# Loads of the adjacency matrix issued from one queue, each transfer spanning all 128 partitions

### What is the reference?

```python
def layer(x, adj, W):
    A_hat = adj + eye(8192)
    d = sum(A_hat, axis=1) ** -0.5
    return relu((d[:, None] * A_hat * d[None, :]) @ (x @ W.T))
h = maximum(layernorm(x), 0.0)
x = x + layer(h, adj, L0_gnn_W)
```

### What was edited?

Before, a load was four transfers, one for each quarter of 32 partitions (`q`), each with its four rows `u` for every partition: the source was walked as `r u e` (32, 4, up to 512). SyncE issued two of them and ScalarE two. After, a load is four transfers, one for each `u`, and each fills all 128 partitions with one row: the source is walked as `q r e` or `a r e` (4, 32, up to 512). SyncE issues all four, and the loads of `x` as well. The bytes, the length of one row, the number of transfers and the semaphore counts are the same.

```diff
-    adj_v = adj.rearrange("(a g u r) (q e) -> g a q r u e", a=NQ, g=G, u=SUB, r=Q, q=NQ)
+    adj_v = adj.rearrange("(a g u r) (q e) -> g a u q r e", a=NQ, g=G, u=SUB, r=Q, q=NQ)
+
+    adj_far = adj.rearrange("(a g u r) (q e) -> g q u a r e", a=NQ, g=G, u=SUB, r=Q, q=NQ)
...
-        def load_quadrants(eng, n, quadrants):
+        def load(eng, n):
+
             run, part = loads[n]
             first, past = run.first * P, (run.first + run.width) * P
-            for q in quadrants:
-                a, c = (part, q) if run.kept else (q, part)
-                to = raw[n % RAW][Q * q:Q * (q + 1), 0:SUB * run.width * P].rearrange("r (u e) -> r u e", u=SUB)
-                eng.dma_start(to, adj_v[run.strip, a, c][:, :, first:past]).then_inc(raw_in[n % RAW], 16)
+            for u in range(SUB):
+                if run.kept:
+                    of = adj_v[run.strip, part, u][:, :, first:past]
+                else:
+                    of = adj_far[run.strip, part, u][:, :, first:past]
+                eng.dma_start(rows_of(n)[:, u], of).then_inc(raw_in[n % RAW], 16)
...
                 if e[0] == "fetch":
                     raw_free(sp, e[1])
-                    load_quadrants(sp, e[1], (0, 1))
+                    load(sp, e[1])
                 elif e[0] == "x":
                     if e[1] >= 1:
                         sp.wait_ge(h_ready, e[1])
-                    nodes_in(sp, xg, e[1], x_in, (0, 1))
+                    nodes_in(sp, xg, e[1], x_in, range(NQ))
...
             for e in timeline:
-                if e[0] == "fetch":
-                    raw_free(act, e[1])
-                    load_quadrants(act, e[1], (2, 3))
-                elif e[0] == "x":
-                    if e[1] >= 1:
-                        act.wait_ge(h_ready, e[1])
-                    nodes_in(act, xg, e[1], x_in, (2, 3))
-                elif e[0] == "sum" and e[2] is not None:
+                if e[0] == "sum" and e[2] is not None:
```

### Where does the old version spend its time?

How to read it: one execution, slowest core, us unless ns; L and a number is a source line. 1 busy time by engine, 2 the same in 40 slices (tenths; PEclk the granted TensorE clock), 3 DMA queues, 4 the chain that set the end, 5 groups by cost and what they waited for, 6 DMA issues and landing times. The chain is left out here.

```text
span 1377.1 us, 12645 instructions
## 1 busy us (share of the span) xinstructions
PE 979.8 (71%) x2305; PEld 432.6 (31%) x2305; DVE 655.4 (48%) x982; ACT 735.5 (53%) x2470; POOL 129.4 (9%) x343
## 2 busy tenths in 40 slices
PE   0014054755858788698787867977859999989987
PEld 0001021322323333243333323423324444444443
DVE  0303314363343654666555535545646566675630
ACT  6877887877878887787685445556520000000001
POOL 0101101011010110110110101001001000000001
PEclk9956576878779899899998988988979999999999
DMA  9999999999999999998999698999989999999951
GB/s 276 335 316 272 297 278 295 336 316 261 307 283 289 335 338 290 255 309 228 287 312 229 157 224 193 228 221 208 222 219 256 259 301 290 285 307 285 279 134 54
DMA packets 251359, 363.79 MB, mean 264 GB/s; under 512 B 27920, under 2 KB 107920, under 8 KB 251280
## 3 DMA queue, kind: packets, MB, share of 16 engines
q1 hardware_dynamic: 134928, 185.72, 50.8%
q10 hardware_dynamic: 116352, 177.26, 47.2%
HBM read 358.68 MB, written 4.19 MB: 263 GB/s over the span
## 5 line engine op out<-in xcount | busy, mean ns | idle before, releaser
L711 PE MATMUL acc<-pool,S 128*128 128x512 f32 x2048 | 959.2, 631 | 252.7 <-DVE pool L615 213.1
L615 DVE STREAM_TRANSPOSE pool<-raw 128x512 f32<-128x512 f32 (+3 forms) x760 | 615.5, 866 | 532.0 <-POOL raw L512 219.3
L569 ACT ACTIVATE junk<-raw 128x512 bf16<-128x512 f32 (+3 forms) x1164 | 657.9, 566 | 283.7 <-DMA raw<-adj 172.9
L711 PEld LDWEIGHTS acc<-pool,S 128*128 128x128 f32 x2048 | 412.0, 204 | 777.8 <-issue 737.1
L569 ACT ACTIVATION_READ_ACCUMULATOR junk<-raw 128x1 f32 x1164 | 217.1, 186 | 0.0
L589 ACT ACTIVATE fin<-aux,factor 128x128 f32<-128x128 f32 x64 | 18.3, 368 | 340.7 <-PE aux L732 233.6
L512 POOL TENSOR_TENSOR raw<-raw,ident 128x32 f32<-128x32 f32 x256 | 56.2, 251 | 620.6 <-DMA raw<-adj 620.6
L722 PE MATMUL fold<-near_sum,same_row 128*32 128x4 f32 x128 | 4.1, 189 | 115.6 <-DVE near_sum L654 115.6
L722 PEld LDWEIGHTS fold<-near_sum,same_row 128*32 128x32 f32 x128 | 2.7, 117 | 128.1 <-DVE near_sum L654 125.1
L528 POOL TENSOR_TENSOR factor<-degree,minus_half 128x4 f32<-128x4 f32 x16 | 16.3, 1018 | 229.9 <-DVE degree L660 162.3
L732 PE MATMUL aux<-wT,total 128*128 128x128 f32 x128 | 20.7, 313 | 20.1 <-DVE total L681 14.2
(11 more groups left out here) (20 smaller groups left out, 25.4 us busy)
## 6 DMA issues: line engine op xcount, KB each, us to landing
raw<-adj SPq DMA_DIRECT2D x560, 256.0 KB, 8.8
raw<-adj ACTq DMA_DIRECT2D x560, 256.0 KB, 9.5
raw<-adj SPq DMA_DIRECT2D x72, 192.0 KB, 7.8
raw<-adj ACTq DMA_DIRECT2D x72, 192.0 KB, 9.1
raw<-adj SPq DMA_DIRECT2D x72, 128.0 KB, 6.0
raw<-adj ACTq DMA_DIRECT2D x72, 128.0 KB, 6.8
raw<-adj SPq DMA_DIRECT2D x72, 64.0 KB, 4.1
raw<-adj ACTq DMA_DIRECT2D x72, 64.0 KB, 4.6
```

What stands on the lines that cost most here:

```text
L569: nc.scalar.activation(junk[:, sums % 2, 0:run.width * P], rows_of(n)[:, u], ACT.Copy, accum_out=to).then_inc(act_summed, 1)
L615: last = nc.vector.transpose(to, of)
L711: last = nc.tensor.matmul(acc[s["bank"]][:], S[:, j, t, :], pool_t[:, SUB * home + t].rearrange("p m r -> p (m r)"), start=k == s["begin"] ...
```

### How long did it take before?

| | |
|---|---|
| median of 3 runs | 1377.49 us (1376.86 to 1385.41) |
| profiled execution, own time | 1378.94 us |
| its span | 1377.1 us |
| TensorE matmul busy | 979.8 us, 71% |
| ScalarE busy | 735.5 us, 53% |
| VectorE busy | 655.4 us, 48% |
| GpSimd busy | 129.4 us, 9% |
| DMA packets on SyncE's queue / ScalarE's queue | 185.72 MB / 177.26 MB |
| read from HBM | 358.68 MB, 263 GB/s over the span with the writes |

### Faster or slower?

Slower: a run takes 161.2% more time than it did.

The changed kernel takes 3600.5 us (median of four runs, 3598.63 to 3602.3) against 1377.17 us for the kernel before, measured beside it: a ratio of 2.612, 95% interval 2.600 to 2.624. The forecast was 4,100 us in a range of 3,400 to 4,500.

What follows compares the result with a forecast made beforehand. The prediction took the DMA engines as the bound: some 350 MB on four engines at 86 GB/s make 4,060 us, narrow rows add a few per cent, computing hides, giving 4,100 us, range 3,400 to 4,500.

Steps and rivals of the forecast that it cites:

- The step that decided: Matrix loads: if dealt by outermost dimensions, each transfer lands on the same 4 engines and twelve stand idle.
- the rate of one engine: Matrix loads: 21.6 GB/s per engine, so four move 86 GB/s and some 350 MB take 4,060 us.
- engines that no longer share HBM with twelve others: Matrix loads: the four working engines may run somewhat faster than in the rows; no size given.
- The few per cent for narrow rows: Loads in narrow runs: shorter rows add a few per cent to the 4,060 us.
- Computing hides under the loads: Whole kernel: all computing, at most 980 us on one engine, hides under the 4,060 us of loading.
- One queue suffices: SyncE's issues: four per load at a median of 368 ns are 1.5 us, less than 3 us per 1 MB.
- way to "not slower": Loads dealt by partitions or rows: sixteen engines work, ScalarE regains part of 172.9 us, about 1,350 us; faster 0.07, within 1% 0.05.

### Why was the prediction right?

**The main cause.** The kernel takes 2.61 times as long because each transfer of the matrix runs on 4 of the 16 DMA engines. The changed source is walked as 4 blocks of 32 rows, and the transfer is dealt out by this outermost 4. Three numbers show it: the DMA share in stretches of loading fell from 1.06 to 0.26 while the loads never paused; the 4-byte packets that end an engine's part fell from 27,920 to 9,296, which is 4 for each of 1,552 transfers of the matrix and 16 for each of 193 others; and with 8 blocks of 16 rows instead, from other rows of the matrix but with queue, partitions and row length unchanged, the share was 0.53, the rate 199 to 204 instead of 102 GB/s, and the time 1,905 instead of 3,600 us.

**The step that decided was right.** The prediction said that the deal goes by the outermost dimension, on the same four engines for every load. That they are the same four is borne out by a run in which ScalarE issued half of the changed transfers: two queues gave the same 26.9% of the sixteen engines and 3,604 us. Which four they are, the records don't say. The Trainium skill (DMA: Bandwidth & Descriptors, "Why a DMA increments its semaphore by 16 and not by 1") has the rule, the largest count up to 16 that divides both outermost sizes; the packet counts with 4, 8 and 16 blocks agree with it. They would agree as well with the smaller of the two sizes, up to 16, since 4, 8 and 16 all divide 128.

**The term that was mis-sized: the rate of one engine.** The forecast of 4,100 us was 14% too long. The sum took 21.6 GB/s, a sixteenth of the 345 GB/s before, and came to 4,060 us. Four engines moved 102 GB/s, 25.5 each: 350 MB at 102 GB/s are 3,430 us, and the other 13 MB and the slices below 102 GB/s make it 3,600. The packets show it: 2 KB took a mean of 85 ns on four engines against 118 before. The prediction named one way to it, engines that no longer share HBM with twelve others, and left it out of the sum; only its range, from 3,400 us, had room for it. The runs put most of the gain elsewhere: with all sixteen engines at work on transfers that fill 128 partitions, in a run that loads 128 rows that follow one another, the mean was 92 ns. So some 26 of the 33 ns came with the form of the transfers, and 7 at most with fewer engines. Why the form matters was not tried. The few per cent for narrow rows were small: nearly all of the page's 40 slices lie between 97 and 107 GB/s.

**Computing hides under the loads**, as forecast. The sums' own work is unchanged (657.5 against 657.9 us), while they wait 1466.6 instead of 172.9 us for loads. TensorE was busy for 1046.4 us, more than the 980 forecast, and that hid as well. SyncE's issues of 1.86 us look like a slow queue and are a full one: with ScalarE issuing half of the transfers the time was the same and SyncE's issues took 3.79 us, and with 128 source rows that follow one another the same queue issued in a median of 0.43 us.

**One queue suffices: right for these transfers, not in general.** With sixteen engines and all 128 partitions in each transfer, one queue moved 362 to 376 GB/s, and the kernel took 1,202 us, 0.876 of the kernel before (that run reads other rows of the matrix, so it measures the transfers, and is no ready replacement). With the quarter transfers of the kernel before (four rows for each of 32 partitions), one queue moved only 225 GB/s and the kernel took 1,669 us. So whether one queue suffices depends here on the form of its transfers. The prediction's way to "not slower" was under-sized: it gave 1,350 us for sixteen engines at work, from ScalarE's waits, and missed that each packet gets quicker, 92 instead of 118 ns.

**What stays open.** With a source of 16 blocks of 8 rows, 16 MB apart, the kernel took 1,976 us on sixteen engines, although a 2 KB packet's median was 84 ns; the mean was 152. With 128 rows that follow one another the mean was 92 ns, from the same queue and to the same partitions. The place of the rows in memory has a part in it: within the run with 16 blocks, loads whose rows begin at a multiple of 2 KB moved 183 GB/s, and loads whose rows begin 1 KB past one 279. What makes them slow was not tried, nor why 8 blocks, 32 MB apart, on eight engines don't suffer (mean 86 ns). Why quarters are slow from one queue was not tried further either. The Trainium skill (SBUF — State Buffer, "Door 1: The DMA port swizzle") says that partitions 0 to 31, and 0 to 63 as well, reach only 8 of the 16 ports, with an asymptote of some 218 GB/s; the 225 GB/s of this run lie close to it, a little above. In the kernel before, SyncE filled partitions 0 to 63 while ScalarE filled 64 to 127; that the missing half explains the lower rate is not shown.

### What carries over to other kernels?

Before a transfer is reshaped, compare the outermost dimension of its source with that of its destination: here as many engines worked on a transfer as its source had outermost blocks, 4, 8 or 16, and a source cut into 4 blocks left twelve of sixteen idle. Two numbers of the profile tell it: the DMA share of a stretch that does nothing but load, and the count of packets under 512 bytes over the count of transfers. Transfers that span all partitions were worth having here (92 instead of 118 ns for 2 KB, from one queue, and both read 128 rows that follow one another), but only with a source whose outermost dimension keeps all the engines.

### What did the runs show of the hardware that was not expected?

- One engine moved 25.5 GB/s when four were at work, 25.1 with eight (201 GB/s), and 22.6 to 23.5 with sixteen that fill all partitions from 128 rows that follow one another (362 to 376 GB/s).
- Sixteen engines on 16 blocks 16 MB apart (1,976 us) were no faster than eight on 8 blocks 32 MB apart (1,905 us); the start of a 2 KB row, at a multiple of 2 KB or 1 KB past one, went with a rate of 183 or 279 GB/s in the former.
- The same quarter transfers moved 341 to 348 GB/s from two queues and 225 GB/s from one.
